# Two attention stages of a gated decoder: value groups placed between the first attention steps, setup loads, key spreads and first gathers reordered

### Which function is being tuned?

```python
# layer 0: kv = c @ W_kv + b_kv; 16 heads of 16; scores of 77 keys; out = (attn @ v) @ W_o + b_o
x = x + tanh(g_xattn[0]) * L0_xattn(layernorm(x), ctx, W_kv, b_kv, W_o, b_o)
x = x + tanh(g_ffn[0]) * top2_of_8_experts(layernorm(x), ...)
# layer 1: 16 heads of 64; q = layernorm(x) @ w_q; k, v = split(ctx @ w_kv); out = (attn @ v) @ w_out + b_out
x = x + tanh(g_xattn[1]) * tanh(gate) * L1_xattn(layernorm(x), ctx, w_q, w_kv, w_out, b_out)
x = x + tanh(g_ffn[1]) * low_rank_ffn(layernorm(x), ...)
```

### What does the change do?

The loads of the setup count on four semaphores instead of one, and the gates and the bias row come last; their scaling moves behind the first spreads. The keys are projected and spread before the values, GpSimd spreads all keys, batch by batch. Of the 12 groups of VW 8 stand before the attention, in both layers, and four between its steps -2, -1 and 0 (the `_ramp` functions). TensorE waits for all low parts after step 0. The conversion of the experts' weights lies two steps later. In layer 1 the products for G and the groups of VW alternate one by one, with waits for each half of G, and the first gathers are issued at the start of the fold.

```diff
-            def k_spread_lo(engine, b):
+            def k_spread(part, b, done):
 
                 for c in range(C):
-                    engine.tensor_tensor(
-                        G0[:, 1, b, c, :].rearrange("p (h k) -> p h k", k=SK),
-                        kT0[:, 1, c, b * SK:(b + 1) * SK].unsqueeze(1).to_broadcast([P, H // C, SK]),
-                        mask16.unsqueeze(2).to_broadcast([P, H // C, SK]), ALU.mult).then_inc(s_g0l, 1)
+                    nc.gpsimd.tensor_tensor(
+                        G0[:, part, b, c, :].rearrange("p (h k) -> p h k", k=SK),
+                        kT0[:, part, c, b * SK:(b + 1) * SK].unsqueeze(1).to_broadcast([P, H // C, SK]),
+                        mask16.unsqueeze(2).to_broadcast([P, H // C, SK]), ALU.mult).then_inc(done, 1)
 
             def sync(sp):
                 sp.dma_start(ctx_sb[0:SK], a["ctx_1024"].rearrange("b k d -> k b d")).then_inc(s_w, 16)
-                sp.dma_start(wkv0, a["L0_xattn_W_kv"].rearrange("(c p) n -> p c n", p=P)).then_inc(s_w, 16)
-                sp.dma_start(wo0, a["L0_xattn_W_o"].rearrange("(c p) n -> p c n", p=P)).then_inc(s_w, 16)
-                sp.dma_start(bkv[0:1], a["L0_xattn_b_kv"].rearrange("(a n) -> a n", a=1)).then_inc(s_w, 16)
-                sp.dma_start(b_row[:], a["L0_xattn_b_o"].rearrange("(a n) -> a n", a=1).to_broadcast([P, D])).then_inc(s_w, 16)
+                sp.dma_start(wkv0, a["L0_xattn_W_kv"].rearrange("(c p) n -> p c n", p=P)).then_inc(s_wk, 16)
+                sp.dma_start(bkv[0:1], a["L0_xattn_b_kv"].rearrange("(a n) -> a n", a=1)).then_inc(s_wk, 16)
+                sp.dma_start(wo0, a["L0_xattn_W_o"].rearrange("(c p) n -> p c n", p=P)).then_inc(s_wo, 16)
                 for lo, name in ((0, "g_xattn"), (2, "g_ffn"), (4, "L1_xattn_gate")):
                     n = a[name].shape[0]
-                    sp.dma_start(gates[:, lo:lo + n], a[name].rearrange("(a n) -> a n", a=1).to_broadcast([P, n])).then_inc(s_w, 16)
+                    sp.dma_start(gates[:, lo:lo + n], a[name].rearrange("(a n) -> a n", a=1).to_broadcast([P, n])).then_inc(s_wg, 16)
+                sp.dma_start(b_row[:], a["L0_xattn_b_o"].rearrange("(a n) -> a n", a=1).to_broadcast([P, D])).then_inc(s_wg, 16)
                 for b in range(B):
                     sp.dma_start(x_res[:, b * TB:(b + 1) * TB, :],
...
+                k_spread(0, 0, s_g0)
                 nc.gpsimd.tensor_tensor(kT0[:, 1], k_full, kT0[:, 0], ALU.subtract).then_inc(s_kl, 1)
-                early(0)
                 pool.wait_ge(s_kl, 1)
-                for b in range(B - 1):
-                    k_spread_lo(nc.gpsimd, b)
-                early(1)
+                k_spread(1, 0, s_g0l)
+                for b in range(1, B):
+                    k_spread(0, b, s_g0)
+                    k_spread(1, b, s_g0l)
+                    if b < B - 1:
+                        early(b - 1)
                 return 2
...
             def scalar(act):
-                act.wait_ge(s_w, 8 * 16)
-                nc.scalar.activation(gtanh[:], gates[:], ACT.Tanh).then_inc(s_gt, 1)
+                act.wait_ge(s_c, 8)
                 act.wait_ge(s_ct, 1)
                 nc.scalar.copy(ctxT[:], banks[:, 0:2, 0:KB]).then_inc(s_ctc, 1)
-                act.wait_ge(s_kc, 1 + 2 * C)
+                act.wait_ge(s_kc, 1 + C)
                 nc.scalar.copy(kT0[:, 0], k_full).then_inc(s_kh, 1)
-                for b in range(B):
-                    vw_hi(act, b)
+                act.wait_ge(s_wg, 4 * 16)
+                nc.scalar.activation(gtanh[:], gates[:], ACT.Tanh).then_inc(s_gt, 1)
+                for v in range(8):
+                    vw_hi(act, *vw_place(v))
+                table_for(ACT.Exp)
+            def vw_place(v):
+                return v // len(VGROUPS), (v % len(VGROUPS),)
+            def scalar_ramp(act, s):
+                if s == -2:
+                    vw_hi(act, *vw_place(8))
+                if s == 0:
+                    for v in range(9, 12):
+                        vw_hi(act, *vw_place(v))
+            def vector_ramp(dve, s):
+                if s == -2:
+                    vw_lo(dve, *vw_place(8))
+                if s == -1:
+                    vw_lo(dve, *vw_place(9))
+                if s == 0:
+                    vw_lo(dve, *vw_place(10))
+                    vw_lo(dve, *vw_place(11))
+            def vw_group(pe, v):
+                b, group = vw_place(v)
+                pe.wait_ge(s_vb, C * (b + 1))
+                vw_product(pe, b, VB0[:, b % 2], W0, C, wo0, group)
+            def tensor_ramp(pe, s):
+                if s == -2:
+                    vw_group(pe, 8)
+                if s == -1:
+                    vw_group(pe, 9)
+                    vw_group(pe, 10)
+                if s == 0:
+                    vw_group(pe, 11)
+                    pe.wait_ge(s_vl, len(VGROUPS) * B)
+                    pe.wait_ge(s_g0, C * B)
+                    pe.wait_ge(s_g0l, C * B)
 
             def tensor(pe):
-                pe.wait_ge(s_w, 8 * 16)
+                pe.wait_ge(s_w, 16)
...
-                for s in (1, 0):
+                for s in range(2):
...
-                for b in range(B):
-                    pe.wait_ge(s_vb, C * (b + 1))
-                    vw_product(pe, b, VB0[:, b % 2], W0, C, wo0)
-                pe.wait_ge(s_g0, C * B)
-                pe.wait_ge(s_g0l, C * B)
+                pe.wait_ge(s_wo, 16)
+                for v in range(8):
+                    vw_group(pe, v)
+                pe.wait_ge(s_g0, C)
+                pe.wait_ge(s_g0l, C)
...
+                dve.wait_ge(s_wk, 2 * 16)
...
-                    vw_lo(dve, b)
-                    if b + 2 < B:
-                        v_spread(b + 2)
-                    if b in (B - 3, B - 2):
-                        early(b + 3 - B)
-                    if b == B - 2:
-                        dve.wait_ge(s_kl, 1)
-                        k_spread_lo(nc.vector, B - 1)
-            return sync, gpsimd, scalar, tensor, vector
+                dve.wait_ge(s_gt, 1)
+                nc.vector.tensor_scalar(b_row[:], b_row[:], gtanh[:, 0:1], None, ALU.mult).then_inc(s_gs, 1)
+                for v in range(8):
+                    vw_lo(dve, *vw_place(v))
+                    if v in (2, 5):
+                        v_spread(2 + v // len(VGROUPS))
+                    if v in (3, 6):
+                        early(v // len(VGROUPS) - 1)
...
-            def drive(eng, step, first, tail):
+            def drive(eng, step, first, tail, ramp=lambda eng, s: None):
...
                     step(s, s % 2, s // 2)
+                    ramp(eng, s)
...
-                            if layer == 0:
-                                w1_hi(act, s, par, pair)
+                        if layer == 0 and ok(s - 2):
+                            w1_hi(act, s - 2, par, pair - 1)
...
-                        if layer == 0 and ok(s):
-                            w1_lo(pool, s)
+                        if layer == 0 and ok(s - 2):
+                            w1_lo(pool, s - 2)
...
+                            tensor_ramp(pe, s)
...
+                early(0)
+                pool.wait_ge(s_kv1, 4)
+                early(1)
+                early(2)
                 pool.wait_ge(s_l1c, 2)
                 pool.wait_ge(s_kvc, 2 * NP_)
                 for b in range(B):
                     wait(pool, s_vw, vw_base[0] + len(VGROUPS) * b)
                     nc.gpsimd.tensor_copy(*v_spread(b, 0)).then_inc(s_vb1, 1)
-                    if b == B - 2:
-                        early(0)
-                        early(1)
-                return 2
+                    if b in (1, 2):
+                        early(b + 2)
+                return 5
...
-                for b in range(B):
-                    wait(act, s_vw, vw_base[0] + len(VGROUPS) * b)
-                    nc.scalar.copy(*v_spread(b, 1)).then_inc(s_vb1a, 1)
-                    g_hi(b, 0)
-                    vw_hi(act, b, (0,))
-                    g_hi(b, 1)
-                    vw_hi(act, b, (1, 2))
+                for k in range(C * B):
+                    if k % len(VGROUPS) == 0:
+                        v_spread_odd(act, k // len(VGROUPS))
+                    g_hi(k)
+                    vw_hi(act, *vw_place(k))
                 table_for(ACT.Exp)
...
+            def vw_group(pe, v):
+                b, group = vw_place(v)
+                pe.wait_ge(s_vb1, b + 1)
+                pe.wait_ge(s_vb1a, b + 1)
+                vw_product(pe, b, VB1, W1_, NP_, w_out, group)
...
             def vector(dve, early):
+                early(0)
+                early(1)
                 dve.wait_ge(s_wt, 1)
...
-                for b in range(B):
-                    g_lo(b, 0)
-                    if b + 1 < B:
-                        k_spread(dve, b + 1)
-                    if b == B - 2:
-                        early(0)
-                        early(1)
-                    vw_lo(dve, b, (0,))
```

(157 more changed lines are left out.)

### What did one profiled run look like?

The page is one execution under the profiler, slowest core; times in us unless marked ns, Lnnn a source line. Parts: engine busy times, 40 slices in busy tenths (PEclk is TensorE's granted clock), DMA queues, the critical chain, the costliest instruction groups (busy, mean ns, idle before and its releaser), DMA issues. The chain is left out here.

```text
span 1242.5 us, 28912 instructions
## 1 busy us (share of the span) xinstructions
PE 1127.6 (91%) x8636; PEld 894.8 (72%) x8637; DVE 865.1 (70%) x1721; ACT 700.0 (56%) x2303; POOL 553.0 (45%) x637
## 2 busy tenths in 40 slices
PE   6699999968769999999999999986999999976997
PEld 4478888845458888888888887883777777753443
DVE  4799999966836645555455553456788888867996
ACT  2499999925234433333333332346788888755774
POOL 4677777755032222222222221046899999630100
PEclk9799999979779999999999999998999999989999
DMA  5250000035333342222222333021111111000112
GB/s 175 73 174 27 1 1 1 1 112 195 102 94 87 91 106 75 73 76 74 74 76 76 76 76 104 19 72 34 31 31 34 35 34 35 9 1 1 35 34 68
DMA packets 93529, 77.50 MB, mean 62 GB/s; under 512 B 49108, under 2 KB 84048, under 8 KB 93329
## 3 DMA queue, kind: packets, MB, share of 16 engines
q1 hardware_dynamic: 86641, 57.93, 16.0%
q0 software_dynamic: 6816, 18.62, 5.5%
HBM read 47.69 MB, written 18.61 MB: 53 GB/s over the span
## 5 line engine op out<-in xcount | busy, mean ns | idle before, releaser
L1337 ACT ACTIVATE work<-banks,b_cols 128x256 f32<-128x256 f32 x312 | 130.8, 470 | 275.5 <-PE banks L1270 274.7
L578 ACT ACTIVATE work<-banks,nmax 128x77 f32<-128x77 f32 x1024 | 272.0, 384 | 0.6 <-issue 0.2
L697 PE MATMUL banks<-region_b,work 128*128 128x256 f16 x1920 | 222.4, 274 | 3.3 <-DVE x_res L513 3.3
L1289 PE MATMUL banks<-region_b,work 128*128 x1872 | 223.5, 273 | 0.0
L697 PEld LDWEIGHTS banks<-region_b,work 128*128 128x128 f16 x1920 | 189.0, 98 | 26.1 <-DVE work L501 2.9
L1353 DVE CAST work<-work 128x512 f16<-128x512 f32 x156 | 71.8, 460 | 183.7 <-ACT work L1337 183.4
L1289 PEld LDWEIGHTS banks<-region_b,work 128*128 128x128 f16 x1872 | 181.5, 98 | 23.4 <-issue 0.2
L631 POOL TENSOR_TENSOR work<-work,srec 128x1232 f32<-128x1232 f32 x64 | 143.8, 2247 | 41.1 <-DVE srec L530 24.5
L478 DVE TENSOR_REDUCE smax<-banks 128x6 f32<-128x462 f32 (+1 forms) x192 | 108.8, 579 | 45.9 <-PE banks L662 43.7
L1245 POOL COPY idx_ring<-slot_token 128x2 int32<-128x2 int32 x39 | 8.3, 213 | 295.8 <-issue 239.1
L578 ACT ACTIVATION_READ_ACCUMULATOR work<-banks,nmax 128x1 f32 x512 | 132.2, 259 | 0.0
(11 more groups left out here) (228 smaller groups left out, 1796.6 us busy)
## 6 DMA issues: line engine op xcount, KB each, us to landing
ys<-work SPq DMA_DIRECT2D x39, 256.0 KB, 2.3
region_a<-in_L_ffn_W SPq DMA_DIRECT2D x31, 256.0 KB, 2.8
region_b<-in_L_ffn_W SPq DMA_DIRECT2D x7, 1024.0 KB, 8.0
x_res<-in_x SPq DMA_DIRECT2D x4, 1024.0 KB, 11.2
xs<-region_b SPq DMA_DIRECT2D x8, 512.0 KB, 3.5
out<-x_res SPq DMA_DIRECT2D x8, 512.0 KB, 2.9
wkv_early<-in_L_xattn_w_kv SPq DMA_DIRECT2D x6, 256.0 KB, 3.8
work<-xs,idx_ring POOLq DMA_INDIRECT x78, 3.2
```

The lines of the kernel that those rows point to most:

```text
L578: nc.scalar.activation(S[:, par, h * SK:(h + 1) * SK], pS[:, b, at:at + SK], ACT.Exp, bias=nmax[:, par, h:h + 1], scale=softmax_scale, **s ...
L697: last = nc.tensor.matmul(pO, PT[:, par, pp, j, :], VW[:, pv, b2, j, :], start=(n == 0), stop=(n == 3 * J - 1))
L1289: last = nc.tensor.matmul(pY[:, s, :], hh[:, b, ph, k, s * P:(s + 1) * P], wB[:, bass.ds(e, 1), o:o + D].rearrange("p a m -> p (a m)"), st ...
L1337: nc.scalar.activation(hf[:, b % 2, k * TT:(k + 1) * TT], banks[:, b, k * TT:(k + 1) * TT], ACT.Gelu, bias=b1f[:, bass.ds(e * FC + (2 * b ...
```

### How long did it take before?

| | before |
|---|---|
| median time | 1244.98 us |
| profiled execution: time, span | 1244.24 us, 1242.5 us |
| granted TensorE clock, mean | 0.961 of full |
| PE, DVE, ACT, POOL busy, of the span | 91%, 70%, 56%, 45% |
| setup of layer 0, 0 to 49.35 us | PE busy 30.73 us |
| first steps of attention 0, 49.35 to 80 us (30.65 us) | PE busy 23.98 us, clock 0.70 |
| fold of layer 1, 768 to 842 us (74 us) | PE busy 67.45 us, clock 0.98 |
| first steps of attention 1, 842 to 870 us (28 us) | PE busy 16.51 us, clock 0.88 |
| steady steps, 870 to 960 us (90 us) | PE busy 89.69 us, clock 0.98 |

### What happened to the run time?

Change in run time: -0.63%.

| | before | after |
|---|---|---|
| median time | 1246.88 us (11 runs) | 1239.26 us (11 runs) |
| ratio | | 0.9937, 95% interval 0.9921 to 0.9953 |
| profiled execution: time, span | 1244.24, 1242.5 us | 1241.06, 1239.3 us |
| granted TensorE clock, mean | 0.961 | 0.960 |
| first value product (VW) | 19.50 us | 20.39 us |

The kernel is about 8 us faster (5.9 to 9.9 us by the interval). The profiled execution of before is one of its faster ones (runs 1243.72 to 1250.28 us), that of after one of its slower ones (1234.38 to 1241.54 us), so the two spans differ by 3.2 us only. The table tells where: in the changed kernel attention 0 reaches its dense part (from its first product with VW on) 3.3 us later, and attention 1 reaches it 81.4 us after the fold's first key product instead of 86.45.

The account below looks back on a forecast made before the run. The prediction took TensorE to set the pace of both preparations. From 1245 us it took 4 for the setup, 1 for the fold and 1 for the clock, giving 1239 us, range 1231 to 1247.

Parts of the forecast that it names:

- setup term: Layer 0 setup and first steps: attention begins some 11 us earlier, third tile's scores come about 7 us later; net -4 us.
- fold term: Layer 1 fold: 3.58 us stall goes, mostly replaced by waits behind short groups; second attention's start gives back about 8; net -1 us.
- clock term: Starts of the attentions: denser work should hold TensorE's clock up and shorten its matmuls, about -1 us.
- The chain behind the four groups between the steps: First attention steps: second tile's maxima wait for group 9's low part; third tile's scores about 7 us later, 8 in attention 1.
- No change in the steady loop: Steady loop, after the attentions' first steps: no change expected.

Follow-up runs that it names:

- layer 1 part alone: Kernel before with only the changed fold_layer1() and ramp hooks; setup of layer 0 and place of expert weights as before: 1237.56 us, ratio 0.9922.
- layer 0 part alone: Kernel before with only the changed loads, key spreads, layer 0 groups and expert weights' place; fold of layer 1 as before: 1246.19 us, ratio 0.9989.

### Why the prediction came out right, and which of its terms did not

The total was right: 1239 us forecast, 1239.26 measured, ratio 0.9937 (0.9921 to 0.9953). It was the sum of a setup term of -4 us, a fold term of -1 and a clock term of -1, and none of the three was measured so. That the sum came out is luck: a setup that brought little or nothing made up for a fold that brought at least 5 us. The base helped too, since the forecast started from the median of three runs, 1245 us, where eleven gave 1246.88.

The main cause of the gain is the place of the first gathers. In the kernel before, VectorE added the gathered rows in the middle of the fold. It waited 3.49 us for one gather, and the instructions that free the PSUM banks stood behind it in its queue: TensorE stood still for 3.58 us, and the 16 key products after that took 3.96 us instead of 2.35. With the gathers moved to the start of the fold and nothing else changed the kernel took 1237.74 us against 1248.56, ratio 0.993 (0.9906 to 0.9953), as much as with all of it. With the whole layer 1 part alone it was 0.9922, with the whole layer 0 part alone 0.9989 (0.9974 to 1.0005).

- The setup term, with eight groups of VW ahead of attention 0 instead of twelve: the attention was to begin some 11 us earlier, and it began 5.3 us earlier (its first transpose went from 46.59 to 41.25 us). TensorE itself did start early (4.78 instead of 9.40 us). What the step missed is that the change brings GpSimd's key spreads forward, from 22.66 to 15.41 us, to the very time of VectorE's value spreads. The two slow each other: four value spreads took 6.66 us instead of 2.93, and the value products started at 20.39 us instead of the 18.5 that I had reckoned (1 us ahead of before). When GpSimd was made to wait for the value spreads, they took 2.93 us, the products started at 17.97 us and the attention at 37.38 us, and the kernel took 1234.65 us, ratio 0.9896. So the overlap accounts for 3.9 of the missing 5.7 us, and the rest is not explained. This is the failed step of the setup term. The Trainium skill describes it in SBUF — State Buffer, "Who interferes with whom": a VectorE instruction with two inputs in SBUF contends with a GpSimd instruction that reads SBUF, and the ports that the two share are an exclusive lock. The traces agree: a value spread has both inputs in SBUF, and its median went from 0.79 us to 1.81 beside GpSimd spreads of 1.2 us each.
- The chain behind the four groups between the steps, which was to bring the third tile's scores about 7 us later against the attention's start, 8 us in attention 1: right in mechanism and size. From the first transpose to the third tile's scores attention 0 took 21.71 us instead of 14.48 (+7.2), attention 1 27.46 instead of 19.03 (+8.4). VectorE idled 6.03 and 9.15 us for the high part of group 9 with the next tile's maxima behind it in its queue. With the groups put back ahead of the attention the times did not rise: ratio 0.9938 for layer 1, 0.9907 for layer 0, against 0.9937. So the groups mostly changed places with this chain; in the profile of layer 1 they were worth 2.3 us, which the times do not resolve.
- The fold term of -1 us, in which the 3.58 us stall goes but is mostly replaced by waits behind short groups: this is the failed step of the fold term. The stall was not replaced: TensorE idles 1.0 us in the whole of the fold now (39.09 us, 38.10 busy). Nor had I counted the slow products after the stall, another 1.6 us. In the profiles the fold with the first steps behind it is 5.05 us shorter (86.45 to 81.4 us), and the gathers moved alone shorten it by 5.15 (to 81.3 us).
- The clock term of -1 us, a denser start that holds the clock up: the start did not gain by it. From the first transpose to the first product with VW the mean granted clock was 0.70 instead of 0.60 in attention 0, but with 24 products more in that stretch; behind the third tile's scores it was 0.63 instead of 0.71, and that part took 12.86 us instead of 11.44. In attention 1 it was 0.84 instead of 0.85. The chain leaves TensorE idle in stretches all the same. What the clock did give lay in the fold: 0.97 before, 1.00 after.
- No change in the steady loop: right. From first to last product with VW attention 1 took 248.06 us before and 247.56 after.

Left open: the profiles find 5 us of the fold's gain, the timed runs 9.7 us for the layer 1 part alone (7.1 to 12.4). Part of the difference is which execution was profiled: that of before was 1244.24 us where its median was 1246.88 to 1248.62. And the stall is not the same in all: where the old fold ran behind the new setup, TensorE idled 4.32 us and the 16 products took 4.47 us, the first 16 products of the fold took 3.87 us instead of 2.34, and the fold 55.48 us instead of 52.06; the changed fold took 39.1 us in all four of its profiles. The clock of the whole executions differs as well: its median was 0.959 in seventeen runs of before and 0.9635 in six with the layer 1 part alone. At the same clock of 0.961 those two took 1243.78 to 1245.07 us and 1240.66 to 1240.95 us, 3 to 4 us apart. Where the higher clock comes from is not shown. The stretch from the first product with VW of attention 0 to the fold, which the change touches only by converting the experts' weights two steps later, took 713 to 719 us over eight profiles, so single ones cannot tell.

### What carries over to other kernels?

Look at what stands in an engine's queue behind a wait for a DMA: here a gather waited for by VectorE stopped TensorE, because the instruction that frees its banks stood behind it, and issuing the gathers some 40 us earlier was worth as much as the whole change. Before filling idle time of TensorE with work that other engines must finish, write out the queues of those engines: here work put between two steps delayed them by about as much as it filled, since the next tile's maxima stood behind it. And when elementwise work is moved to GpSimd, or earlier on it, look at what VectorE does at that very time.

### What did the runs show of the hardware?

- VectorE's spreads of 128x616 fp32 elements with both inputs in SBUF took 0.79 us alone and 1.81 us beside GpSimd's fp16 spreads (1.23 us each); a scaling of the 128x256 bias row took 0.33 us before and 0.99 us beside them.
- One idle stretch of 3.58 us in a fold that was dense otherwise cost TensorE more than itself: the next 16 products took 3.96 us instead of 2.35, and the mean granted clock of 832 to 842 us was 0.83, a mixture of its two levels (1.2 and 2.4 GHz), where the end of the fold without the stall had 1.00.
- A gather of 128 rows of 1 KB held GpSimd for about 0.95 us and took 4.2 to 4.7 us from issue to landing beside the loads of the next stage (medians of the two buffers, 824 to 834 us of the kernel before).
